# Routing every token block alone, scores ahead of the neighbour's probabilities, and the second norm's root on VectorE

### What does this kernel compute?

```
# _L0_gnn_ref, on _layernorm(x); the result is added to x
e = einsum('bnd,bmd->bnm', x @ W1, x @ W2);  e = leaky_relu(e, 0.2)
e = where(adj > 0, e, -1e12)
h = relu(softmax(e) @ (x @ W3))
# _L0_ffn_ref, on _layernorm(x + h); the result is added to x + h
probs = softmax(flat @ router_w.T);  topk_probs, topk_idx = top_k(probs, 2)
topk_probs = topk_probs / (sum(topk_probs) + 1e-09)
y_e = (silu(x @ w1[e].T) * (x @ w3[e].T)) @ w2[e].T       # H = 341
out = sum over the two experts of topk_probs * y_e
```

### Which lines change?

Groups of blocks become single blocks (GROUPS). TensorE's products of block i stand ahead of the transposes of block i-1's probabilities, and its scores directly behind them. ScalarE makes the first norm of block i+1 at the end of step i. The statistics of the first norm of blocks 4 to 15 are all taken in steps 0 to 2, and all of x is loaded ahead of the weights. The weights are split in steps 2 to 9. The root of the second norm, a power instruction of GpSimd, becomes a shift, a subtraction and four Newton rounds on VectorE. The rings of rows and of places become deeper. Cut to its core:

```diff
@@ -15,16 +15,18 @@
...
-GROUPS = [(b, b + 1) for b in range(0, NB - 2, 2)] + [(NB - 2,), (NB - 1,)]
+GROUPS = [(b,) for b in range(NB)]
 NG = len(GROUPS)
...
 NORM_OF = {b: k for k, blocks in enumerate(FIRST_NORMS) for b in blocks}
-AHEAD = 4
-
-
-STEP_OF = {b: blocks[-1] + 2 + (blocks.index(b) if r < NG - 3 else 0) for r, blocks in enumerate(GROUPS) for b in blocks}
+
+NORM_STEP = {k: k - 2 for k in range(2, len(FIRST_NORMS))}
+SPLIT_FROM = 2
+SR = 4
+
+STEP_OF = {b: b + 2 for b in range(NB)}
 STEPS = NB + 4
@@ -43,7 +45,7 @@
...
 LAG, BEHIND = 2, 3
-RING, XR, WR, YR = 6, 6, 3, 4
+RING, XR, WR, YR = 8, 6, 3, 4
@@ -199,22 +202,21 @@
...
             sp.dma_start(adj_sb[N:P, :], adj).then_inc(adj_in, 16)
-            for b in range(1, 4):
+            for b in range(1, NB):
                 sp.dma_start(x_in[:, b], x_blocks[b]).then_inc(x_loaded[b], 16)
...
                 sp.dma_start(w_raw[e][:], weights[e]).then_inc(w_loaded[e], 16)
-            for b in range(4, NB):
-                sp.dma_start(x_in[:, b], x_blocks[b]).then_inc(x_loaded[b], 16)
...
+                e = i - SPLIT_FROM
...
                b = i - 2
@@ -303,6 +305,13 @@
...
                     last.then_inc(xnT_done, 1)
+                    pe.wait_ge(xnT_set, i + 1)
+                    wait(pe, q_set, i)
+                    PE.matmul(q_ps[:], scores_w[:], xnT[i % 2][:], start=True, stop=True).then_inc(q_done, 1)
+                    wait(pe, v_set, i)
+                    for at in tiles(i):
+                        last = PE.matmul(v_ps[:, at], xnT[i % 2][:, at], g3[:], start=True, stop=True, skip_group_check=True)
+                    last.then_inc(v_done, 1)
                 b = i - 1
@@ -311,13 +320,11 @@
...
                 if i < NB:
-                    pe.wait_ge(xnT_set, i + 1)
-                    wait(pe, q_set, i)
-                    PE.matmul(q_ps[:], scores_w[:], xnT[i % 2][:], start=True, stop=True).then_inc(q_done, 1)
-                    wait(pe, v_set, i)
+                    pe.wait_ge(q_set, i + 1)
+                    wait(pe, low_set, i)
                     for at in tiles(i):
-                        last = PE.matmul(v_ps[:, at], xnT[i % 2][:, at], g3[:], start=True, stop=True, skip_group_check=True)
-                    last.then_inc(v_done, 1)
+                        last = PE.matmul(e_ps[:, at], qT[:, at], xnT[i % 2][:, at], start=True, stop=True, skip_group_check=True)
+                    last.then_inc(e_done, 1)
                 if 0 <= b < NB:
@@ -325,12 +332,6 @@
...
                     last.then_inc(pv_done, 1)
-                if i < NB:
-                    pe.wait_ge(q_set, i + 1)
-                    wait(pe, low_set, i)
-                    for at in tiles(i):
-                        last = PE.matmul(e_ps[:, at], qT[:, at], xnT[i % 2][:, at], start=True, stop=True, skip_group_check=True)
-                    last.then_inc(e_done, 1)
                 for b in SECOND_OF[i]:
@@ -406,20 +407,17 @@
...
+            def first_norm(b):
+                sc.wait_ge(shift_set, NORM_OF[b] + 1)
+                wait(sc, xnT_done, b - 1)
+                for t in range(TI):
+                    c = b * TI + t
+                    last = SCA.activation(xn[b % 2][:, t, :], x_in[:, b, t, :], ACT.Identity, bias=shift[:, c:c + 1],
+                                          scale=rstd[:, c:c + 1])
+                last.then_inc(xn_set, 1)
+
+            first_norm(0)
             for i in range(STEPS):
-                if i < NB:
-                    sc.wait_ge(shift_set, NORM_OF[i] + 1)
...
-                for r in ROUTE_OF[i]:
...
                 if i < NB:
@@ -432,6 +430,11 @@
...
                     last.then_inc(probs_set, 1)
+                for r in ROUTE_OF[i]:
+                    n = len(GROUPS[r]) * TI
+                    sc.wait_ge(lg_shifted, r + 1)
+                    SCA.activation(expo[:, 0:n].rearrange("p t e -> p (t e)"), logits[:, 0:n].rearrange("p t e -> p (t e)"),
+                                   ACT.Exp).then_inc(lg_exp, 1)
                 if i < NB:
@@ -458,11 +461,14 @@
...
                     second_copy(s)
-                if i < E:
...
-                    SCA.activation(w_split[i % 2][:, 0, :], w_raw[i % 2][:], ACT.Copy).then_inc(w_hi_set, 1)
+                if i + 1 < NB:
+                    first_norm(i + 1)
+                e = i - SPLIT_FROM
+                if 0 <= e < E:
+                    sc.wait_ge(w_loaded[e % 2], 16 * (e // 2 + 1))
+                    if e >= 2:
+                        sc.wait_ge(w_stored[e % 2], 16 * (e // 2))
+                    SCA.activation(w_split[e % 2][:, 0, :], w_raw[e % 2][:], ACT.Copy).then_inc(w_hi_set, 1)
@@ -548,11 +554,18 @@
...
                         dve.wait_ge(xn2_set, GROUPS[r - 2][-1] + 1)
-                    moments(stats2, n, mean2[r % 2][:, 0:n], var_eps2[r % 2][:, 0:n]).then_inc(var2_set, 1)
+                    settle(moments(stats2, n, mean2[r % 2][:, 0:n], var_eps2[r % 2][:, 0:n]))
...
                 n = len(GROUPS[r]) * TI
-                dve.wait_ge(rstd2_set, r + 1)
+                v, y, z = var_eps2[r % 2][:, 0:n], rstd2[r % 2][:, 0:n], newton[:, 0:n]
+
+                settle(DVE.tensor_scalar(seed[:, 0:n], v.bitcast(i32), 1, None, ALU.arith_shift_right))
+                settle(DVE.tensor_scalar(y.bitcast(i32), seed[:, 0:n], -1.0, float(0x5f3759df), ALU.mult, ALU.add))
+                for _ in range(4):
+                    settle(DVE.scalar_tensor_tensor(z, y, -0.5, y, ALU.mult, ALU.mult))
+                    settle(DVE.tensor_tensor(z, z, v, ALU.mult))
+                    settle(DVE.scalar_tensor_tensor(y, z, 1.5, y, ALU.add, ALU.mult))
                 DVE.scalar_tensor_tensor(shift2[r % 2][:, 0:n], mean2[r % 2][:, 0:n], -1.0, rstd2[r % 2][:, 0:n], ALU.mult,
@@ -625,7 +638,7 @@
...
             constants()
-            for b in range(1, AHEAD):
+            for b in FIRST_NORMS[1]:
                 first_moments(b)
@@ -649,17 +662,21 @@
...
                     DVE.reciprocal(row_scale[:], row_sum[:]).then_inc(scale_set, 1)
-                if i + AHEAD < NB:
-                    first_moments(i + AHEAD)
+                for k, step in NORM_STEP.items():
+                    if step == i:
+                        for c in FIRST_NORMS[k]:
+                            first_moments(c)
                 if 0 <= i - 2 < NB and i - 2 == GROUPS[GROUP_OF[i - 2]][-1]:
...
                     route_on(r)
-                if i + AHEAD < NB and i + AHEAD == FIRST_NORMS[NORM_OF[i + AHEAD]][-1]:
-                    first_shift(NORM_OF[i + AHEAD])
-                if i < E:
-                    dve.wait_ge(w_hi_set, i + 1)
-                    DVE.tensor_tensor(w_split[i % 2][:, 1, :], w_raw[i % 2][:], w_split[i % 2][:, 0, :].bitcast(fp32),
+                for k, step in NORM_STEP.items():
+                    if step + 1 == i:
+                        first_shift(k)
+                e = i - SPLIT_FROM
+                if 0 <= e < E:
+                    dve.wait_ge(w_hi_set, e + 1)
+                    DVE.tensor_tensor(w_split[e % 2][:, 1, :], w_raw[e % 2][:], w_split[e % 2][:, 0, :].bitcast(fp32),
                                       ALU.subtract).then_inc(w_lo_set, 1)
@@ -778,28 +795,21 @@
...
-            def second_power(r):
-                n = len(GROUPS[r]) * TI
-                pool.wait_ge(var2_set, r + 1)
-                power(rstd2[r % 2][:, 0:n], var_eps2[r % 2][:, 0:n]).then_inc(rstd2_set, 1)
-
             def scatter(r, b):
...
...
             for i in range(STEPS + 1):
-                b = i - 2
-                if 0 <= b < NB and b == GROUPS[GROUP_OF[b]][-1]:
-                    second_power(GROUP_OF[b])
-                if i + AHEAD < NB and i + AHEAD == FIRST_NORMS[NORM_OF[i + AHEAD]][-1]:
-                    first_power(NORM_OF[i + AHEAD])
+                for k, step in NORM_STEP.items():
+                    if step == i:
+                        first_power(k)
                 for r, blocks in enumerate(GROUPS):
...
                     for b in blocks:
```

More of the change, by code:

```diff
@@ L100, in bass_gnn_moe_kernel @@
         att = sb("att", [P, TI, C])
+        newton, seed = sb("newton", [P, RT]), sb("seed", [P, RT], i32)
         mean2, var_eps2, rstd2, shift2 = (ring(n, 2, [P, RT]) for n in ("mean2_", "var_eps2_", "rstd2_", "shift2_"))
@@ L113, in bass_gnn_moe_kernel @@
         first, second = sb("first", [P, RT]), sb("second", [P, RT])
-        where = [ring(f"where{k}_", 2, [P, RT], i32) for k in range(2)]
+        where = [ring(f"where{k}_", SR, [P, RT], i32) for k in range(2)]
         number, used_i = sb("number", [1, E]), sb("used_i", [1, E], i32)
@@ L152, in bass_gnn_moe_kernel @@
             sem(n) for n in ("pT_done", "pT_set", "pv_done", "att_set", "x2_set"))
-        var2_set, rstd2_set, xn2_set, x2T_done, x2T_set, second_set = (
-            sem(n) for n in ("var2_set", "rstd2_set", "xn2_set", "x2T_done", "x2T_set", "second_set"))
+        xn2_set, x2T_done, x2T_set, second_set = (
```

(42 more changed lines are left out.)

### What did one profiled run look like?

The page is one execution under the profiler, slowest core; times in us unless marked ns, Lnnn a source line. Parts: engine busy times, 40 slices in busy tenths (PEclk is TensorE's granted clock), DMA queues, the critical chain, the costliest instruction groups (busy, mean ns, idle before and its releaser), DMA issues.

```text
span 659.4 us, 8029 instructions
## 1 busy us (share of the span) xinstructions
PE 444.7 (67%) x2121; PEld 336.7 (51%) x2121; DVE 388.0 (59%) x1067; ACT 313.4 (48%) x652; POOL 402.8 (61%) x324
## 2 busy tenths in 40 slices
PE   3576655558665631004998899999999998997930
PEld 2454544446554431003666666666666676775720
DVE  5553748676566484141766676767767766664730
ACT  4557656556675431002554555555555555553520
POOL 4011044775775557771177787778778787687755
PEclk9767667677687755555999999999999999997975
DMA  8943342411122111146367888878788787777522
GB/s 230 308 145 115 116 148 91 152 58 60 61 62 72 34 58 51 53 182 260 119 159 197 201 194 201 210 190 210 181 215 209 204 207 188 196 161 211 102 25 27
DMA packets 59597, 96.61 MB, mean 147 GB/s; under 512 B 7072, under 2 KB 44320, under 8 KB 53536
## 3 DMA queue, kind: packets, MB, share of 16 engines
q1 hardware_dynamic: 32992, 77.34, 35.0%
q0 software_dynamic: 26560, 18.76, 19.3%
HBM read 61.75 MB, written 34.33 MB: 146 GB/s over the span
## 4 chain that ended last, share of the span: by engine, by line
POOL 32%; issue 20%; PE 17%; ACT 12%; DMA 9%; DVE 8%; SPq 1%; POOLq 0%; ACTq 0%; DVEq 0%
POOL out_dram L818 26%; DMA out_dram<-y_row,xt 7%; POOL sorted_rows L791 6%; PE ps L316 4%; ACT rows L401 3%; PE ps L319 3%; PE ps L311 2%; ACT att L454 2%; PE ps L267 2%; PE ps L268 1%; ACT probs L433 1%; PE ps L269 1%; DVE low L636 1%; ACT xn2T L459 1%; ACT w L465 1%
## 5 line engine op out<-in xcount | busy, mean ns | idle before, releaser
L818 POOL DMA_INDIRECT out_dram<-y_row,xt x156 | 248.4, 1592 | 107.9 <-issue 45.8
L791 POOL DMA_INDIRECT sorted_rows<-rows,where x128 | 125.1, 977 | 48.6 <-issue 37.9
L489 ACT ACTIVATE act<-ps 128x512 f32<-128x512 f32 (+1 forms) x117 | 69.9, 597 | 155.3 <-PE ps L269 155.3
L724 DVE TENSOR_TENSOR hid<-ps,act 128x512 f32<-128x512 f32 (+1 forms) x117 | 80.7, 690 | 99.1 <-PE ps L269 99.0
L267 PE MATMUL ps<-x_hi,w 128*128 128x512 f32 (+1 forms) x234 | 100.2, 428 | 1.9 <-DMA w<-split_w 1.9
L268 PE MATMUL ps<-x_lo,w 128*128 128x512 f32 (+1 forms) x234 | 93.2, 398 | 0.0
L269 PE MATMUL ps<-x_hi,w 128*128 128x512 f32 (+1 forms) x234 | 93.1, 398 | 0.0
L706 DVE TENSOR_TENSOR hid_lo<-hid,hid_hi 128x512 fp32r<-128x512 f32 (+1 forms) x117 | 80.2, 686 | 9.4 <-ACT hid_hi L476 9.4
L774 POOL TENSOR_TENSOR rstd<-var_eps,minus_half 128x8 f32<-128x8 f32 (+3 forms) x14 | 25.7, 1839 | 95.4 <-DVE var_eps L518 95.4
L476 ACT ACTIVATE hid_hi<-hid 128x512 fp32r<-128x512 f32 (+1 forms) x117 | 72.7, 622 | 0.0
L267 PE MATMUL ps<-hid_hi,w 128*128 128x512 f32 (+1 forms) x117 | 49.5, 423 | 21.5 <-ACT y_sb L481 21.5
(11 more groups left out here) (137 smaller groups left out, 748.9 us busy)
## 6 DMA issues: line engine op xcount, KB each, us to landing
w<-split_w SPq DMA_DIRECT2D x39, 1066.0 KB, 5.6
xt<-sorted_rows SPq DMA_DIRECT2D x39, 260.0 KB, 2.8
split_w<-w SPq DMA_DIRECT2D x8, 1066.0 KB, 5.0
w_raw<-weights_dram SPq DMA_DIRECT2D x8, 533.0 KB, 6.2
x_in<-x_dram SPq DMA_DIRECT2D x16, 256.0 KB, 5.5
out_dram<-x_in SPq DMA_DIRECT2D x16, 256.0 KB, 2.3
out_dram<-y_row,xt POOLq DMA_INDIRECT x156, 4.4
sorted_rows<-fill SPq DMA_DIRECT2D x9, 260.0 KB, 2.9
```

The source lines that it names most:

```text
L489: SCA.activation(act[j % 2][0:m, :], h1_ps[j % 2][0:m, :], ACT.Silu).then_inc(act_set, 1)
L724: DVE.tensor_tensor(hid[j % 3][0:m, :], h3_ps[j % 2][0:m, :], act[j % 2][0:m, :], ALU.mult).then_inc(hid_set, 1)
L791: POOL.indirect_dma_start(out=sorted_rows, out_offset=bass.IndirectOffsetOnAxis(ap=where[k][r % 2][:, c:c + 1], axis=0), in_=rows[k][:, b ...
L818: POOL.indirect_dma_start(out=out, out_offset=bass.IndirectOffsetOnAxis(ap=xt[i % XR][:, g, C:C + 1].bitcast(i32), axis=0), in_=y_row[i % ...
```

### What were the times without the change?

| | before |
|---|---|
| time, median of 3 runs | 661.68 us (661.56 to 663.38) |
| the profiled execution | 661.12 us, span 659.4 us |
| TensorE matmul busy | 444.7 us (67%) |
| VectorE busy | 388.0 us (59%) |
| ScalarE busy | 313.4 us (48%) |
| GpSimd busy | 402.8 us (61%) |
| of that, the 128 scatters into the sorted rows | 125.1 us |
| of that, the 14 power instructions | 25.7 us |

### What happened to the run time?

The kernel now needs 5.2% more time.

| | before | after |
|---|---|---|
| time, median of 4 runs | 661.62 us (661.18 to 663.38) | 697.05 us (695.10 to 698.46) |
| span of the profiled execution | 659.4 us | 695.3 us |
| start of the last of the 128 scatters | 298.19 us | 332.05 us |
| from there to the end of the span | 361.2 us | 363.3 us |

After over before is 1.052, 95% interval 1.050 to 1.054: slower by 35.4 us. The last scatter starts 33.9 us later; the expert stage adds only 2 us to that. So the loss lies in the first stage.

What follows compares the result with a forecast made beforehand. VectorE, routing in every step, was to bound the first stage: steps up to the last block's places near 312 us, scatters ending near 322 instead of 297.9. That is 24 us more, taken as 22: 684 us, between 660 and 700.

Steps and rivals of the forecast that it cites:

- 14.7 us of a step: VectorE's work per step: scores 2.2, maxima 0.4, residual to variance 2.6, row sums 0.9, root 3.1, ranking 3.5, places 2.0.
- The row of scatters at the end: GpSimd's 39 scatters after the last root, 248.8 to 297.9 us; some 40 us go if steps keep their length.
- the sum: First stage: step 3 near 46 us, seven steps of 19.2, six of 15.9, 36 for the last three; scatters end near 322.
- A plain step: Step without a weight split: VectorE's 14.7 us of work plus about 1.2 us of waiting, 15.9 us.
- the wait for the counts: VectorE's wait between ranking and places, for ScalarE and TensorE: 2.7 us in the kernel before, about 1.2 stay.
- A step with a weight split: High half comes at the end of ScalarE's step, low half stands ahead of places: about 19.2 us.
- step 3: Begins near 46 us, an estimate: three steps without routing, the first beginning near 10.
- the last three: Final steps up to the last block's places: 36 us, as 16, 13 and 7.
- the early steps: Steps before step 3, without routing; the least certain term, for which 24 us of loss was taken as 22.
- The other side: Both waits vanish: steps of 16.0 and 14.7 us, scatters end near 290, kernel 654 us; chance of faster 0.15.
- 15 operations of some 0.2 us, 3.1: Second norm's root on VectorE in every step: 15 dependent small operations, 3.1 us.

### Why was the prediction right?

The forecast was 684 us, slower by 22, between 660 and 700: VectorE would route in every step and close it, and the longer steps would outweigh what is won at the end, where GpSimd's scatters stood in a row. Measured were 697.05 us, slower by 35.4: 13 us above the forecast and 3 us under the end of its range. VectorE does close every plain step, so the direction came out for the reason given; of the loss the forecast had less than two thirds.

The main cause is the second norm's root on VectorE, 15 small dependent operations, in a kernel that routes every block alone, so that they stand in every step ahead of the chain that ends it. With the root alone put back on GpSimd, the kernel took 649.4 us: 47.7 less, and 1.9% less than the kernel before. The forecast had the root in its sum, at 3.1 of 14.7 us of a step, but did not single it out; routing in every step, which it put first, is not the loss by itself: put alone on the kernel before it took 665.2 us, 0.4% more.

The parts of the change do not add:

| all else as changed | root on VectorE | root on GpSimd |
|---|---|---|
| blocks in pairs | 654.4 us | 653.8 us |
| blocks alone | 697.05 us | 649.4 us |

In pairs the root costs time too: with it on VectorE the last block's scores start at 230.7 us instead of 223.8. It does not reach the end there, because with the root on GpSimd the scatters wait in program order behind a power instruction, and the last one starts at 291.8 us instead of 291.7.

- **The row of scatters at the end, "some 40 us go": half of that went.** From the end of the last block's root to the start of the last scatter it was 49.6 us before (248.60 to 298.19) and is 27.7 after (304.38 to 332.05). The last block still needs its norm, ranking and places, 13.8 us, then its scatters, 8.9 us; between them they waited 4.9 us for the scatters of the block ahead, which the sum left out. The row before held 40 scatters, not 39, and the last ended at 299.1 us, not 297.9.
- **A plain step (without a weight split) of 15.9 us: 16.77.** VectorE's operations were counted right (14.7 forecast; 16.77 less the 2.15 us wait is 14.6). The term that was mis-sized is the wait for the counts: 1.2 forecast, 2.15 measured. It started from the 2.7 us of the kernel before (how they become 1.2 the forecast does not say), where TensorE ran the second norm's transposes and the router (the product that gives each token's logits for the experts) in 0.66 and 1.06 us:

```profile
193.48 0.66 PE L287 MATMUL ps<-ident,rows 128*128 128x128 f32 x4 [0.57 <-ACT rows L401]
194.98 1.06 PE L296 MATMUL ps<-rw,xn2T 128*128 128x8 f32 x8 [0.84 <-ACT xn2T L459]
```

In the kernel after, behind 4.03 us without work, it took 1.11 and 1.87, at a granted clock of 0.50. With extra products on TensorE one plain step had both at 0.66 and 1.06 again: its wait was 1.02 us and the step 15.64. So 1.2 was right for the higher level, and what the forecast left out is that TensorE would fall to the lower one. The Trainium skill, page "TensorE: Matmul & The Clock Gate", section "Part 1: The HAM clock gate", says that the throttled state is the default and that activity releases it. The trace agrees, with 0.50 in that stretch and, with the root back on GpSimd, 1.00 where the idle time was 1.00 us.
- **A step with a weight split of 19.2 us: 18.9.** That the low half waits there for the high half was foreseen; it waited 3.1 us each.
- **The sum, measured against forecast.** Start of step 3: 48.5 us against 46 (+2.5); seven steps with a split: 132.3 against 134.4 (-2.1); six plain ones: 100.6 against 95.4 (+5.2); the last three: 36.8 against 36 (+0.8); the queue of scatters (+4.9). That is 11 us more than forecast for the last scatter, and the expert stage gave 2 more. The sum gave 24 us and was lowered to 22 because the early steps were least certain; those came out 2.5 us longer, and it is luck that the 2 us are near the 1.2 by which the scatter missed in the row before had made the 24 too long.
- **The other side, that VectorE's waits for counts and high halves vanish and the kernel gains: they did not.** It waited 17.0 us for counts and 21.9 for high halves. But the thought missed the nearer way to a gain: not the waits, the root.
- **The root, "15 operations of some 0.2 us, 3.1": 2.99 us.** With three of four rounds left out, nine operations less, the kernel took 663.6 us, 33.5 less; nine times the 0.196 us from one start to the next, for 16 blocks, is 28 us. The Trainium skill, page "VectorE: DVE Perf Modes", section "The TRN2 errata — SBUF-src ops pay a fixed extra latency per instruction", gives (N+151)/0.96 for an fp32 tensor_tensor add, in ns with N elements per partition, and calls it exact at 512 and 2048. By it 4 elements take an estimated 161 ns; the trace has 161 in the median of the Newton rounds' operations.

Of the 3.73 us that a plain step loses by the root's move, 2.66 lie ahead of the second norm, where the operations stand. Some 1.13 lie behind it, up to the counts, and are TensorE's clock: the one step in which the extra products brought the speed of both groups (transposes and router) back is shorter by 1.13 us, with the root still on VectorE. Still open is what decides the level: in that step 2.04 us were idle before the transposes, and in another, with 2.05 us idle, both groups took 1.11 and 1.87 us.

### What carries over to other kernels?

Before moving a short operation to another engine, count how often it will stand there and what waits behind it: one power instruction of 1.04 us beside other work became 15 operations of 2.99 us in line, 16 times over. Where a change has two parts that load the same step, time its four corners; here, from the corner with neither (653.8 us), single routing gave 4.4 us back, the root's move cost 0.6, within the spread of the runs, and both together cost 43. Then look in the trace why a corner is cheap: in pairs the root's cost was only hidden, by scatters that stood behind another instruction. A wait read from a trace holds only while its engines stay as busy as they were.

### What was not expected of the hardware?

TensorE's granted clock made the step longer by more than the work that was added to VectorE: with 4.03 us idle before them, four transposes took 1.11 us and the router's eight products 1.87, at a granted clock of 0.50; with 1.00 us idle, 0.66 and 1.06, at 1.00. An operation of VectorE on 4 elements per partition took 0.16 us and one on 256 took 0.42, so halving a routing's width by taking one block instead of two saved only about 1 of the 6.5 us of ranking and places.
